# Second layernorm folded into centred weights and a factor on y; the residual x2 formed by one vector operation from PSUM

## The chip, the cores and the metric

The kernel runs on one core of a Trainium2 chip. The metric is the device time in microseconds (us), less being better. Engines are named as in the profile: PE is TensorE (PEld its weight loads), DVE is VectorE, ACT is ScalarE, POOL is GpSimd, SP is SyncE, which issues the DMAs here.

## The reference

A gated block on 64 batches of a 128 x 256 array: cross attention, then a feed-forward net whose output is turned into spike counts. Cut to what matters:

```python
x = x + tanh(g_xattn) * attention(layernorm(x), ctx)      # 8 heads of 16, rotary on half of each head
n = (x - mean(x)) / sqrt(var(x) + 1e-5)                    # second layernorm, over the 256 columns
h = square(relu(n @ W_fc.T))                               # 256 -> 1024
y = h @ W_proj.T                                           # 1024 -> 256
for _ in range(5):                                         # the spikes
    reset = mem > 1; mem = 0.9 * mem + y - reset; spikes += mem > 1
out = x + tanh(g_ffn) * spikes / 5
```

The first layernorm, of the attention's input, is not touched. The number of spikes is a step function of y alone, so the kernel counts how many of five thresholds y exceeds.

## The kernel before

The 64 batches are worked off as 32 units of two. A unit's arrays are 128 channels by 2 x 256 = 512 columns. Each unit passes through stages some iterations apart: loading and the first layernorm three iterations ahead of the scores, the q and k projections and the rotary part two ahead, the row maxima one ahead, then scores and exponentials, the sum of v products, the output projection one iteration behind and the feed-forward net two behind, the spike counts three behind. So in a middle iteration six or seven units are in work at once.

What runs when is written out by hand. `SCHEDULE` (line 104) gives each step a slot; an iteration has 64 slots, and every engine's program is the list of its own steps in the order of slots. Each engine works its list strictly in order, and semaphores join the lists. No planner changes that order. A slot is a place in an order and no time.

PSUM has eight banks: two for scores, two for row maxima, `u_bank`, `y_bank`, and `ga` and `gb`, which many small products share. `ga` holds in turn the q projection, the v projection, the output projection (`wo`), the transposes ahead of the feed-forward net (`turn`) and half of its first products. Whoever empties `ga` lets PE write the next product into it.

The part that the change touches, for a unit, in order:

- PE `project_out` (line 789) forms `wo` times the attention output `on` in `ga`. ACT (line 542) turns it into `attn`, with the gate as scale and a bias. POOL (line 438) adds the residual `xr` to `attn`, which gives `x2`.
- DVE computes mean and variance of x2 (`statistics`, line 606), POOL the inverse deviation `rs2` (`inverse_deviation`, line 394, two small operations), DVE the normalised `xn2` (`normalize`, line 617, two operations of 256 columns).
- PE transposes `xn2` into `ga` (`turn`, line 795), ACT copies it as `xh` (line 529), DVE forms the rest `xl` (line 709), and PE multiplies both with `wfc` (`first_product`), then after relu and square with `wproj` (`second_product`) into `y_bank`. ACT copies `y_bank` to `y_sb` (line 525). DVE counts the thresholds: `cnt`, five operations, and `fo`, the output (lines 624 to 644).

Other operations that the text speaks of: `turned` (DVE, line 687, two halves), `scaled` (POOL, line 266) and their sum (POOL, line 275) are the rotary part of a later unit; they start when ACT has emptied q from `ga` (line 496) and k from `gb` (line 500). ACT (lines 510 and 514) and POOL (lines 280 and 285) then cut q and k into bfloat16 parts. `mx` (DVE, line 674) are the 16 row maxima of a unit, each from a bank that PE fills at line 825. `hid_lo` (POOL, line 405) is the low half of the hidden layer, four per unit. At the start of the program DVE splits `wfc` into a high and a low half (`split`, line 599); the raw `wfc` lies in the tile `probs`, which ACT may fill with exponentials only later.

Of the kernel before, what the change touches and what calls it, by code (L numbers as in the profile page):

```python
# [56 lines left out]
class Unit:  # L57


    def __init__(self, r, k):  # L60
        self.r, self.k = r, k
        self.par = k % 2
        self.fixed = isinstance(r, int)

    def exists(self):
        return not self.fixed or 0 <= 2 * self.r + self.k < UNITS

    def number(self):
        return 2 * self.r + self.k

    def count(self, per, plus):

        n = 2 * per * self.r + (per * self.k + plus)
        return min(n, per * UNITS) if self.fixed else n

    def pair_count(self, per, plus):

        n = per * self.r + (per * (self.k // 2) + plus)
        return n


def wait(eng, sem, value):

    if isinstance(value, int) and value <= 0:
        return
    eng.wait_ge(sem, value)


def wait_apart(eng, sem, value, met):


    if isinstance(value, int):
        wait(eng, sem, value)
        return
    value = eng.snap(value)
    eng.wait_ge(met, 16)
    eng.wait_ge(sem, value)

# [13 lines left out]
    "attn": [63], "xh": [17], "relu": [41, 41, 45, 52], "square": [41, 44, 51, 64],  # L112
# [4 lines left out]
    "recip": [23], "stats2": [4], "norm2": [12], "xl": [19], "count": [26, 27, 31, 44, 46, 60],  # L117
# [5 lines left out]
def due(at, s, ahead, step, n=0):  # L123

    slot = SCHEDULE[step][n]
    u = at(ahead - slot // SLOTS)
    return u if slot % SLOTS == s and u.exists() else None


def build(nc, x, ctx_in, gx, gf, wq, wk, wv, wo, bq, bk, bv, bo, wfc, wproj, cos, sin, eye, out,  # L130
# [7 lines left out]
    with ctx:  # L138
# [9 lines left out]
        def sem(name):  # L148
# [5 lines left out]
        wv_sb, wo_sb = sb("wv_sb", [C, C]), sb("wo_sb", [C, C])  # L154
        eye_sb = sb("eye_sb", [128, 128])
# [20 lines left out]
        st2, mv2, ve2, rs2 = (sb("st2", [128, NB, 6]), sb("mv2", [128, NB, 2]),  # L176
                              sb("ve2", [128, NB]), sb("rs2", [128, NB]))
# [16 lines left out]
        attn = sb("attn", [128, W])  # L194
        xn2 = sb("xn2", [128, NB, T])
# [23 lines left out]
        st2_done, mv2_done, ve2_done, rs2_done, xn2_done = (  # L219
# [19 lines left out]
        stored = [sem("stored0"), sem("stored1")]  # L239

        def iterations(eng, body, once=lambda i: None):

            def at(r, k):
# [717 lines left out]
```

## Time and profile before

| | |
|---|---|
| time, median of 3 runs | 1000.24 us (997.94 to 1000.66) |
| the profiled execution | 997.97 us, of which its span, first to last instruction, is 996.2 us |
| PE, PEld busy | 897.6 us (90%), 693.0 us (70%) |
| DVE busy | 822.0 us (83%) |
| ACT busy | 722.0 us (72%) |
| POOL busy | 700.7 us (70%) |
| mean granted PE clock | 0.982 of full speed |
| DMA | 40.6% of the 16 engines' span |

The times of single rows lie within the span of 996.2 us; launch and end add 1.8 us. The profile's chain of waits, which follows the work that ended last back to what released it, gives DVE 31% of the span, POOL 20%, PE 17%, "issue" (waits for nothing that is recorded) 15% and ACT 10%. A busy PE is not PE at its peak: its matmuls overlap, and their ends are modelled. An engine that is busy for 83% may still be what all others wait for, if its idle time lies in one place of each iteration; this is read from the timeline of one iteration, not from the totals.

In the timeline rows below, the columns are: start in us from the span's start, duration in us (of all operations that the row merges), engine, line, operation, output<-inputs, shapes, count, and in brackets the idle time of the engine just before, with what ended it.

### The profile page before, as it was taken

The numbers are of one execution on the slowest core, as the hardware profiler recorded it, in microseconds if no ns is written. First come the engines' busy times: TensorE is split into PE (matmuls) and PEld (weight loads), VectorE is DVE, ScalarE is ACT, GpSimd is POOL, SyncE is SP. The second block draws the span as 40 slices with busy tenths as digits, with TensorE's granted clock in tenths as the row PEclk, the third lists the DMA queues.
The fourth block names the chain that finished last, engine by engine and source line by source line (L and its number), as shares of the span: only waits on it lengthen the run. The fifth ranks groups of instructions, "written<-read, shape, count | busy, mean of one in ns | idle before, by whom it ended". The sixth has DMA issues, their size and how long they took to land.

```text
span 996.2 us, 22160 instructions
## 1 busy us (share of the span) xinstructions
PE 897.6 (90%) x7874; PEld 693.0 (70%) x7874; DVE 822.0 (83%) x1453; ACT 722.0 (72%) x1283; POOL 700.7 (70%) x485
## 2 busy tenths in 40 slices
PE   1687999999999999999999999999999999999986
PEld 0243677777777777777777777777777777777766
DVE  4898798888889888888988888899888888986524
ACT  2256877777877787787778778877877787776763
POOL 1546778777777877777787777778777777872343
PEclk9779999999999999999999999999999999999999
DMA  5434444344434534443444444335444433533110
GB/s 152 111 97 125 115 119 124 104 120 113 105 103 114 130 101 118 111 116 99 109 130 106 115 122 114 94 103 130 112 111 124 110 97 101 128 94 92 44 47 22
DMA packets 168642, 106.57 MB, mean 107 GB/s; under 512 B 25590, under 2 KB 160086, under 8 KB 168534
## 3 DMA queue, kind: packets, MB, share of 16 engines
q1 hardware_dynamic: 168534, 105.17, 40.6%
q8 instruction: 63, 1.03, 0.5%
q14 instruction: 45, 0.37, 0.1%
HBM read 36.11 MB, written 8.91 MB: 45 GB/s over the span
## 4 chain that ended last, share of the span: by engine, by line
DVE 31%; POOL 20%; PE 17%; issue 15%; ACT 10%; SPq 3%; DMA 1%; POOLq 0%; ACTq 0%; DVEq 0%
DVE cnt L635 13%; DVE mx L674 11%; POOL hid_lo L405 6%; POOL qk L275 6%; PE u_bank L852 4%; PE score L837 3%; PE max L825 3%; POOL x L438 2%; POOL scaled L266 2%; PE y_bank L890 2%; POOL rs L399 2%; DVE st L608 2%; ACT xh L529 2%; ACT xn_hi L491 2%; ACT hidden L472 2%
## 5 line engine op out<-in xcount | busy, mean ns | idle before, releaser
L550 ACT ACTIVATE probs<-score 128x512 f32<-128x512 f32 x512 | 289.6, 594 | 102.1 <-PE score L837 102.1
L674 DVE TENSOR_REDUCE mx<-max 128x2 f32<-128x512 f32 x512 | 331.0, 681 | 28.4 <-PE max L825 26.8
L405 POOL TENSOR_TENSOR hid_lo<-hidden,hid_hi 128x512 fp32r<-128x512 f32 x128 | 200.8, 1569 | 158.7 <-ACT hid_hi L478 157.9
L825 PE MATMUL max<-stack 96*128 96x256 bf16 x1024 | 198.1, 281 | 31.1 <-DVE mx L674 30.6
L837 PE MATMUL score<-stack 99*128 99x256 bf16 x1024 | 176.6, 275 | 1.4 <-DMA stack<-mparts 1.4
L890 PE MATMUL y_bank<-wproj_hi,hid_hi 128*128 128x256 f32 x512 | 169.4, 331 | 0.0
L687 DVE TENSOR_TENSOR turned<-qk,sin_sb 32x1024 f32<-32x1024 f32 x64 | 96.9, 1515 | 70.1 <-ACT qk L496 69.0
L635 DVE SCALAR_TENSOR_TENSOR cnt<-y_sb,cnt 128x512 f32<-128x512 f32 x128 | 146.1, 1142 | 0.5
L890 PE MATMUL y_bank<-wproj_hi,hid_lo 128*128 128x256 f32 x512 | 143.3, 280 | 0.0
L890 PE MATMUL y_bank<-wproj_lo,hid_hi 128*128 128x256 f32 x512 | 142.9, 279 | 0.0
L825 PEld LDWEIGHTS max<-stack 96*128 96x128 bf16 x1024 | 74.0, 99 | 98.8 <-DVE mx L674 60.3
L852 PE MATMUL u_bank<-probs,vp 128*32 128x256 f32 x2048 | 137.5, 386 | 0.0
L266 POOL TENSOR_TENSOR scaled<-qk,cos_sb 64x1024 f32<-64x1024 f32 x31 | 104.8, 3381 | 18.2 <-ACT qk L496 18.1
L837 PEld LDWEIGHTS score<-stack 99*128 99x128 bf16 x1024 | 94.4, 98 | 26.1 <-issue 9.1
L890 PEld LDWEIGHTS y_bank<-wproj_hi,hid_hi 128*128 128x128 f32 x512 | 96.7, 189 | 11.9 <-issue 8.6
L890 PEld LDWEIGHTS y_bank<-wproj_hi,hid_lo 128*128 128x128 f32 x512 | 97.2, 190 | 8.8 <-issue 7.7
L890 PEld LDWEIGHTS y_bank<-wproj_lo,hid_hi 128*128 128x128 f32 x512 | 96.4, 188 | 0.0
L280 POOL TENSOR_TENSOR qk<-qk,parts 128x1024 f32<-128x1024 f32 x31 | 66.4, 2144 | 36.2 <-ACT parts L510 36.2
L852 PEld LDWEIGHTS u_bank<-probs,vp 128*32 128x32 f32 x2048 | 53.5, 109 | 47.1 <-issue 21.2
L472 ACT ACTIVATE hidden<-hidden 128x512 f32<-128x512 f32 x128 | 80.5, 629 | 1.0
L478 ACT ACTIVATE hid_hi<-hidden 128x512 fp32r<-128x512 f32 x128 | 80.2, 626 | 0.1
L285 POOL TENSOR_TENSOR parts<-qk,parts 128x1024 bf16<-128x1024 f32 x31 | 66.7, 2150 | 17.4 <-ACT parts L514 17.4
(92 smaller groups left out, 1926.7 us busy)
## 6 DMA issues: line engine op xcount, KB each, us to landing
stack<-parts SPq DMA_DIRECT2D x384, 128.0 KB, 2.5
xa<-in_x SPq DMA_DIRECT2D x32, 256.0 KB, 3.8
ca<-in_ctx SPq DMA_DIRECT2D x32, 256.0 KB, 3.7
xr<-in_x SPq DMA_DIRECT2D x32, 256.0 KB, 2.8
oc<-usb SPq DMA_DIRECT2D x128, 64.0 KB, 2.4
rec<-scratch SPq DMA_DIRECT2D x128, 64.0 KB, 2.2
out<-fo SPq DMA_DIRECT2D x32, 256.0 KB, 2.3
sums<-usb SPq DMA_DIRECT2D x128, 4.0 KB, 2.1
```

The costliest lines, as they stand in the source:

```text
L266: arith.tensor_tensor(scaled[:, :, :].rearrange("p n (b t) -> p (n b) t", b=NB), qk[u.par][0:H * ROT, :, :].rearrange("p n (b t) -> p (n b ...
L405: nc.gpsimd.tensor_tensor(hid_lo[:, f, :, :], hid[f % 2], hid_hi[:, f, :, :].bitcast(F32), ALU.subtract).then_inc(lo_done, 1)
L472: nc.scalar.activation(hid[f % 2], relu[f % 2], ACT.Square).then_inc(hid_done, 1)
L478: nc.scalar.activation(hid_hi[:, f, :, :], hid[f % 2], ACT.Copy).then_inc(hi_done, 1)
L550: nc.scalar.activation(probs[:, n % 8, :, :], score_bank[n % 2][:, :].rearrange("p (n t) -> p n t", n=2), ACT.Exp, scale=1.0 / D ** 0.5).t ...
L635: nc.vector.scalar_tensor_tensor(out=cnt[n % 2][:, :], in0=y, scalar=thresholds[n], in1=cnt[(n - 1) % 2][:, :], op0=ALU.is_gt, op1=ALU.add ...
L674: nc.vector.tensor_reduce(mx[u.par][:, :, n // H, n % H], max_bank[n % 2][:, :].rearrange("p (n t) -> p n t", n=2), AX.X, ALU.max, negate= ...
L687: nc.vector.tensor_tensor(turned[dst:dst + half, :, :].rearrange("p n (b t) -> p (n b) t", b=NB), qk[u.par][src:src + half, :, :].rearrang ...
L825: last = nc.tensor.matmul(max_bank[n % 2][:, half * T:(half + 1) * T], q[0:KROWS, half * 128:half * 128 + 128], k[0:KROWS, :], start=True, ...
L837: last = nc.tensor.matmul(score_bank[n % 2][:, half * T:(half + 1) * T], k[0:KROWS + 3, half * 128:half * 128 + 128], q[0:KROWS + 3, :], s ...
L852: last = nc.tensor.matmul(u_bank[32 * j:32 * j + 32, top * T:(top + 1) * T], vp[u.par][:, 2 * b + half, 4 * top + j, :], probs[:, (4 * g + ...
L890: last = nc.tensor.matmul(y_bank[:, b * T:(b + 1) * T], hh[:, f, half, b * C:(b + 1) * C], w[:, 2 * f + half, :], start=(f == 0 and half = ...
```

## The change

1. **x2.** The gate is multiplied into the weights once (`wo_gated`), and `x2 = (ga + bias_o) + xr` is one DVE operation that reads PSUM. `attn` on ACT and the addition on POOL go. PE's next product into `ga` (the q projection) now waits for this DVE operation, where it waited for ACT's `attn`.
2. **The normalisation.** Positive homogeneity is used: y of n is y of (x - mean) divided by the variance. The mean is removed by centring `wfc` over its 256 inputs at the start of the program: PE multiplies it with a constant 1/256 matrix into the score banks, and DVE subtracts, four operations. PE transposes x2 itself, without waiting for statistics. DVE computes the inverse variance `iv2` in two operations on 128 x 2 values, and ACT applies it as scale when it copies y, in two operations of 256 columns where there was one of 512. `xn2` on DVE and `rs2` on POOL go.
3. **Waits.** The rules for who may write `ga` and `gb` next are written by a helper, `take`; waits for constants move to their first use, among them ACT's wait for the split of `wfc`, which now stands ahead of the first exponential.

The table loses `attn` and `rs2`, x2 moves from slot 72 to 67, and `norm2` becomes `inverse2` in the same slot 12. The diff, cut to its core:

```diff
-    "rope": [24], "rest1": [24], "part3": [25], "gated": [60], "x2": [72], "rs2": [19],
+    "rope": [24], "rest1": [24], "part3": [25], "gated": [60], "x2": [67],
...
+def take(eng, held, sem, value):
+    if held:
+        wait(eng, *held)
+    held[:] = sem, value
...
 POOL
-                    if u := due(at, s, -1, "x2"):
-                        wait(pool, attn_out, u.count(1, 1))
-                        wait(pool, xr_in[u.par], u.pair_count(16, 16))
-                        wait(pool, fo_done, u.count(1, -1))
-                        nc.gpsimd.tensor_tensor(
-                            x2[u.par][:, :, :], xr[u.par][:, :, :],
-                            attn[:, :].rearrange("p (b t) -> p b t", b=NB), ALU.add
-                        ).then_inc(x2_done, 1)
-                    if u := due(at, s, -2, "rs2"):
-                        inverse_deviation(u, mv2, ve2, rs2, mv2_done, ve2_done, rs2_done, xn2_done)
...
 ACT
-                if i == -1:
-                    act.wait_ge(s_split, 2)
...
-                        nc.scalar.activation(y_sb[:, :], y_bank[:, :], ACT.Copy).then_inc(y_out, 1)
+                        wait(act, iv2_done, u.count(1, 1))
+                        for b in range(NB):
+                            last = nc.scalar.activation(y_sb[:, b * T:(b + 1) * T], y_bank[:, b * T:(b + 1) * T],
+                                                        ACT.Copy, scale=iv2[u.par][:, b:b + 1])
+                        last.then_inc(y_out, 1)
...
-                    if u := due(at, s, -1, "attn"):
-                        wait(act, wo_mm, u.count(1, 1))
-                        wait(act, x2_done, u.count(1, 0))
-                        nc.scalar.activation(attn[:, :], ga[:, :], ACT.Identity,
-                                             scale=gate_x[:, :], bias=bias_o[:, :]).then_inc(attn_out, 1)
...
+                            if u.k == 0 and n == 0:
+                                act.wait_ge(s_split, 2)
...
 DVE
+                    nc.vector.tensor_scalar(wo_gated[:, :], wo_sb[:, :], gate_x[:, :], None, ALU.mult
+                                            ).then_inc(s_wo, 1)
...
                 if i == -1:
+                    dve.wait_ge(s_mean, 1)
+                    for n in range(2):
+                        for f in range(2):
+                            cols = wfc_sb[:, n, f * 512:(f + 1) * 512]
+                            nc.vector.tensor_tensor(cols, cols, score_bank[f][:, :], ALU.subtract
+                                                    ).then_inc(s_centred, 1)
+                    dve.wait_ge(s_centred, 4)
                     split(wfc_sb, wfc_hi, wfc_lo, 0)
...
+                    if u := due(i, s, -1, "x2"):
+                        wait(dve, wo_mm, u.count(1, 1))
...
+                        wait(dve, xr_in[u.par], u.pair_count(16, 16))
+                        wait(dve, fo_done, u.count(1, -1))
+                        wait(dve, xt_mm, u.count(1, -1))
+                        nc.vector.scalar_tensor_tensor(
+                            out=x2[u.par][:, :, :], in0=ga[:, :].rearrange("p (b t) -> p b t", b=NB),
+                            scalar=bias_o[:, :], in1=xr[u.par][:, :, :], op0=ALU.add, op1=ALU.add
+                        ).then_inc(x2_done, 1)
...
-                    if u := due(at, s, -2, "norm2"):
-                        wait(dve, xt_mm, u.count(1, 0))
-                        normalize(u, xn2, x2[u.par], mv2, rs2, rs2_done, xn2_done)
+                    if u := due(i, s, -2, "inverse2"):
+                        wait(dve, mv2_done, u.count(1, 1))
+                        wait(dve, iv2_done, u.count(1, 0))
+                        wait(dve, y_out, u.count(1, -1))
+                        nc.vector.tensor_scalar(ve2[:, :], mv2[:, :, 1], EPS, None, ALU.add).then_inc(ve2_done, 1)
+                        wait(dve, ve2_done, u.count(1, 1))
+                        nc.vector.reciprocal(iv2[u.par][:, :], ve2[:, :]).then_inc(iv2_done, 1)
...
 PE
                 if i == -1:
+                    pe.wait_ge(s_ffn, 32)
+                    pe.wait_ge(s_const, 4)
+                    for f in range(2):
+                        for n in range(2):
+                            last = nc.tensor.matmul(score_bank[f][:, :], mean_sb[:, :],
+                                                    wfc_sb[:, n, f * 512:(f + 1) * 512],
+                                                    start=(n == 0), stop=(n == 1))
+                    last.then_inc(s_mean, 1)
...
             def project_q(u):
                 wait(pe, xn_lo_done, u.count(1, 1))
-                wait(pe, attn_out, other(u, -4).count(1, 1))
...
+                take(pe, in_ga, q_out, u.count(1, 1))
...
             def project_out(u):
+                take(pe, in_ga, x2_done, u.count(1, 1))
-                nc.tensor.matmul(ga[:, :], wo_sb[:, :], on[:, :], start=True, stop=True).then_inc(wo_mm, 1)
+                nc.tensor.matmul(ga[:, :], wo_gated[:, :], on[:, :], start=True, stop=True).then_inc(wo_mm, 1)
...
             def turn(u):
-                wait(pe, xn2_done, u.count(1, 1))
+                wait(pe, x2_done, u.count(1, 1))
+                take(pe, in_ga, xl_done, u.count(1, 1))
```

How the programs of two engines read before and after. On DVE, a middle iteration, from the end of one unit's spike count (`fo`) to the end of another's normalisation. Before:

```order
L640 SCALAR_TENSOR_TENSOR fo1<-cnt0,gates,x21 128x512
L687 TENSOR_TENSOR turned<-qk1,sin_sb 32x1024
L608 BN_STATS st2<-x21 128x6 x2
...
L687 TENSOR_TENSOR turned<-qk1,sin_sb 32x1024
L674 TENSOR_REDUCE mx0<-max1 128x2
L674 TENSOR_REDUCE mx0<-max0 128x2
L674 TENSOR_REDUCE mx0<-max1 128x2
L674 TENSOR_REDUCE mx0<-max0 128x2
L620 TENSOR_SCALAR xn2<-x21,mv2,rs2 128x256 x2
L674 TENSOR_REDUCE mx0<-max1 128x2
L674 TENSOR_REDUCE mx0<-max0 128x2
L709 TENSOR_TENSOR xl1<-ga,xh1 128x512
```

After, the same stretch (the digits at the ends of names are buffer numbers):

```order
L633 SCALAR_TENSOR_TENSOR fo1<-cnt0,gates,x21 128x512
L700 SCALAR_TENSOR_TENSOR x21<-ga,bias_o,xr1 128x512
L680 TENSOR_TENSOR turned<-qk1,sin_sb 32x1024
L599 BN_STATS st2<-x21 128x6 x2
...
L680 TENSOR_TENSOR turned<-qk1,sin_sb 32x1024
L667 TENSOR_REDUCE mx0<-max1 128x2
L667 TENSOR_REDUCE mx0<-max0 128x2
L667 TENSOR_REDUCE mx0<-max1 128x2
L667 TENSOR_REDUCE mx0<-max0 128x2
L712 TENSOR_SCALAR ve2<-mv2 128x2
L714 RECIPROCAL iv21<-ve2 128x2
L667 TENSOR_REDUCE mx0<-max1 128x2
```

The x2 operation has come in between `fo` and the first `turned`, and two operations on 128 x 2 values stand where two on 128 x 256 stood; nothing else on DVE has moved.

On POOL, the same iteration, around the rotary part. Before:

```order
L405 TENSOR_TENSOR hid_lo<-hidden,hid_hi 128x512
L438 TENSOR_TENSOR x21<-xr1,attn 128x512
L266 TENSOR_TENSOR scaled<-qk1,cos_sb 64x1024
L405 TENSOR_TENSOR hid_lo<-hidden,hid_hi 128x512
L397 TENSOR_TENSOR ve2<-mv2,eps_sb 128x2
L399 TENSOR_TENSOR rs2<-ve2,minus_half 128x2
L275 TENSOR_TENSOR qk1<-scaled,turned 64x1024
L280 TENSOR_TENSOR qk1<-qk1,parts 128x1024
```

After:

```order
L401 TENSOR_TENSOR hid_lo<-hidden,hid_hi 128x512
L261 TENSOR_TENSOR scaled<-qk1,cos_sb 64x1024
L401 TENSOR_TENSOR hid_lo<-hidden,hid_hi 128x512
L270 TENSOR_TENSOR qk1<-scaled,turned 64x1024
L275 TENSOR_TENSOR qk1<-qk1,parts 128x1024
```

Three operations per unit have gone, one ahead of `scaled` and two ahead of the rotary sum; the rest stands in the same order.

On PE, the start of the program, where the first unit's row maxima end. After:

```order
L826 MATMUL max0<-stack0 128x256 x2
L754 MATMUL score0<-probs,mean_sb 128x512 x2
L754 MATMUL score1<-probs,mean_sb 128x512 x2
L826 MATMUL max1<-stack0 128x256 x2
L814 MATMUL gb<-eye_sb,mx0 16x128 x2
L764 MATMUL gb<-ca_hi,wqk_hi 128x512
```

The four products with the constant matrix stand between the fifteenth and the sixteenth row maximum of the first unit; before, these two maxima followed each other. In the rest of PE's program nothing has moved. SP's order is unchanged.

## Rows read from the trace of the kernel before

**Rows 1.** Stretches: PE, PEld, DVE, ACT, POOL busy us (count), granted clock, DMA.
```profile
479.90:508.83 28.93, 27.37 (x246) 21.50 (x246) 25.37 (x46) 22.43 (x40) 22.36 (x16) 1.00 0.45 112
```

**Rows 2.** Timeline of DVE, middle of the program.
```profile
482.00 0.69 DVE L709 TENSOR_TENSOR xl<-ga,xh 128x512 fp32r<-128x512 f32 x1 [0.42 <-ACT xh L529]
...
496.90 0.73 DVE L640 SCALAR_TENSOR_TENSOR fo<-cnt,gates,x 128x512 f32<-128x512 f32 x1
499.81 1.30 DVE L687 TENSOR_TENSOR turned<-qk,sin_sb 32x1024 f32<-32x1024 f32 x1 [2.18 <-ACT qk L496]
...
506.43 1.29 DVE L674 TENSOR_REDUCE mx<-max 128x2 f32<-128x512 f32 x2 [0.67 <-PE max L825]
507.63 1.68 DVE L620 TENSOR_SCALAR xn<-x,mv,rs 128x256 f32<-128x256 f32 x2
...
510.93 0.69 DVE L709 TENSOR_TENSOR xl<-ga,xh 128x512 fp32r<-128x512 f32 x1 [0.42 <-ACT xh L529]
...
514.80 2.31 DVE L635 SCALAR_TENSOR_TENSOR cnt<-y_sb,cnt 128x512 f32<-128x512 f32 x1
```

**Rows 3.** Timeline of POOL, same stretch.
```profile
498.75 1.28 POOL L438 TENSOR_TENSOR x<-xr,attn 128x512 f32<-128x512 f32 x1
500.00 3.36 POOL L266 TENSOR_TENSOR scaled<-qk,cos_sb 64x1024 f32<-64x1024 f32 x1
503.32 2.26 POOL L405 TENSOR_TENSOR hid_lo<-hidden,hid_hi 128x512 fp32r<-128x512 f32 x1
...
506.48 2.36 POOL L275 TENSOR_TENSOR qk<-scaled,turned 64x1024 f32<-64x1024 f32 x1
510.00 2.15 POOL L280 TENSOR_TENSOR qk<-qk,parts 128x1024 f32<-128x1024 f32 x1 [1.17 <-ACT parts L510]
...
514.42 2.14 POOL L285 TENSOR_TENSOR parts<-qk,parts 128x1024 bf16<-128x1024 f32 x1 [0.51 <-ACT parts L514]
```

**Rows 4.** Timeline of ACT, same stretch.
```profile
496.98 0.78 ACT L542 ACTIVATE attn<-ga,bias_o,gate_x 128x512 f32<-128x512 f32 x1
...
499.09 0.69 ACT L496 ACTIVATE qk<-ga,bq_sb 128x512 f32<-128x512 f32 x1 [0.24 <-PE ga L760]
...
508.87 1.06 ACT L510 ACTIVATE parts<-qk 128x1024 bf16<-128x1024 f32 x1 [1.62 <-POOL qk L275]
...
511.26 0.61 ACT L525 ACTIVATE y_sb<-y_bank 128x512 f32<-128x512 f32 x1
512.31 1.09 ACT L550 ACTIVATE probs<-score 128x512 f32<-128x512 f32 x2 [0.44 <-PE score L837]
```

**Rows 5.** Timeline of PE, same stretch.
```profile
494.99 1.02 PE L793 MATMUL ga<-on,wo_sb 128*128 128x512 f32 x2
...
498.10 0.48 PE L760 MATMUL ga<-xn_hi,wqk_hi 128*128 128x512 f32 x1
...
509.37 0.66 PE L804 MATMUL ga<-eye_sb,xn 128*128 128x128 f32 x4 [0.94 <-DVE xn L620]
```

**Rows 6.** Timeline of DVE, the first and the last xl of the regular part.
```profile
107.77 0.69 DVE L709 TENSOR_TENSOR xl<-ga,xh 128x512 fp32r<-128x512 f32 x1 [0.42 <-ACT xh L529]
...
887.10 0.69 DVE L709 TENSOR_TENSOR xl<-ga,xh 128x512 fp32r<-128x512 f32 x1 [0.42 <-ACT xh L529]
```

**Rows 7.** Timeline of DVE, start of the program.
```profile
45.60 0.69 DVE L674 TENSOR_REDUCE mx<-max 128x2 f32<-128x512 f32 x1 [0.17 <-PE max L825]
...
54.00 1.21 DVE L687 TENSOR_TENSOR turned<-qk,sin_sb 32x1024 f32<-32x1024 f32 x1 [1.33 <-ACT qk L496]
...
55.85 2.66 DVE L687 TENSOR_TENSOR turned<-qk,sin_sb 32x1024 f32<-32x1024 f32 x1
```

**Rows 8.** Timeline of POOL, start of the program.
```profile
54.04 3.38 POOL L266 TENSOR_TENSOR scaled<-qk,cos_sb 64x1024 f32<-64x1024 f32 x1 [8.76 <-ACT qk L496]
```

**Rows 9.** Stretch at the start, columns as in rows 1.
```profile
44.70:52.90 8.20, 6.06 (x19) 2.82 (x18) 7.62 (x12) 0.83 (x2) 0.58 (x1) 0.50 0.50 122
```

**Rows 10.** Timeline of PE, end of the program.
```profile
974.98 0.66 PE L804 MATMUL ga<-eye_sb,xn 128*128 128x128 f32 x4 [0.30 <-DVE xn L620]
```

More of the change, by code:

```diff
@@ L57, with __init__, ahead @@
 class Unit:
-    def __init__(self, r, k):
-        self.r, self.k = r, k
+    def __init__(self, k):
+        self.k = k
         self.par = k % 2
[L63 to L69, printed above, removed]
+    def ahead(self, n):
+        return Unit(self.k + n)
     def count(self, per, plus):
-        n = 2 * per * self.r + (per * self.k + plus)
-        return min(n, per * UNITS) if self.fixed else n
+        return min(per * self.k + plus, per * UNITS)
     def pair_count(self, per, plus):
-        n = per * self.r + (per * (self.k // 2) + plus)
-        return n
+        return per * (self.k // 2) + plus
 def wait(eng, sem, value):
[L84 to L97, printed above, removed]
+    if value > 0:
+        eng.wait_ge(sem, value)
+def take(eng, held, sem, value):
+    if held:
+        wait(eng, *held)
+    held[:] = sem, value
 SLOTS = 64
@@ L120, with place, due @@
 }
[L123 to L127, printed above, removed]
+EDGE = 4
+FIRST = {
+}
+LAST = {
+}
+def place(k, ahead, step, n):
+    slot = (k - ahead) * SLOTS + SCHEDULE[step][n]
+    if k < EDGE and step in FIRST:
+        slot += FIRST[step][k]
+    if k >= UNITS - EDGE and step in LAST:
+        slot += LAST[step][k - UNITS + EDGE]
+    return slot
+def due(i, s, ahead, step, n=0):
+    k = i + ahead - SCHEDULE[step][n] // SLOTS
+    for k in (k, *range(EDGE), *range(UNITS - EDGE, UNITS)):
+        if 0 <= k < UNITS and place(k, ahead, step, n) == i * SLOTS + s:
+            return Unit(k)
+    return None
 def build(nc, x, ctx_in, gx, gf, wq, wk, wv, wo, bq, bk, bv, bo, wfc, wproj, cos, sin, eye, out,
@@ L241, in iterations @@
         def iterations(eng, body, once=lambda i: None):
-            def at(r, k):
-                return lambda ahead: Unit(r, k + ahead)
-            first, last = LAG // 2 + 2, (UNITS - LEAD) // 2 - 1
-            for i in range(-LEAD, 2 * first):
-                body(at(0, i))
+            for i in range(-LEAD, UNITS + LAG):
+                body(i)
                 once(i)
-            for i in range(2 * first, 2 * (last + 1)):
-                body(at(0, i))
-            for i in range(2 * (last + 1), UNITS + LAG):
-                body(at(0, i))
         def vector_splits(u):
-            return u.fixed and u.number() == 0
+            return u.k == 0
         def scale_qk(eng, arith, u):
@@ L505, in body @@
                         wait(act, k_out, u.count(1, 1))
-                        other = Unit(u.r, u.k - 1)
+                        other = u.ahead(-1)
                         for b in range(NB):
@@ L648, in max_parts @@
                 wait(dve, mt_mm, u.count(1, 1))
-                other = Unit(u.r, u.k - 1)
+                other = u.ahead(-1)
                 wait(dve, m_stacked[other.par], other.pair_count(48, 48))
@@ L772, in project_k @@
                 wait(pe, ca_lo_done, u.count(1, 1))
-                wait(pe, mr_done, other(u, -2).count(1, 1))
-                wait_peeled(u, k_out, other(u, -1).count(1, 1))
+                take(pe, in_gb, k_out, u.count(1, 1))
                 project(gb, 1, ca_hi, ca_lo).then_inc(k_mm, 1)
@@ L809, in turn_max @@
                 wait(pe, max_done, u.count(ITEMS, ITEMS))
-                wait(pe, relu_done, other(u, -3).count(FCH, 3))
-                wait_peeled(u, k_out, other(u, 1).count(1, 1))
+                if u.k == 0:
+                    pe.wait_ge(s_w, 16 * 5)
+                take(pe, in_gb, mr_done, u.count(1, 1))
                 for half in range(2):
```

230 lines of the change are left out of this document (111 added, 119 removed).

## The prediction

> **What bounds the kernel now.** The totals don't tell: PE is busy for 90% of the span and DVE for 83%, and neither waits for one thing only. I read the timeline of one iteration instead. The start of `xl` on DVE comes at 482.00 and again at 510.93 us [rows 2], 28.93 us apart, and from the first at 107.77 to 887.10 [rows 6] there are 779.33 us, which is 27 such periods to within 2 us. So three quarters of the run are one period repeated, and what the change does to it counts 27-fold.
>
> Next I followed who ends whose waiting inside a period. DVE works without a gap from `xl` at 482.00 to the end of `fo` at 496.90 + 0.73 = 497.63, then idles 2.18 us until ACT has emptied the q projection (`turned`, 499.81). POOL works from 498.75 to 508.84 without a wait: residual addition, `scaled`, `hid_lo`, 0.90 us of `rs2`, rotary sum [rows 3]. ACT then waits 1.62 us for that sum, cuts the first parts at 508.87 and only then copies `xh` [rows 4]; DVE's next `xl` waits for `xh`. That is a closed loop:
>
> - DVE from xl to the end of fo: 15.63 us
> - on to ACT's q copy at 499.09 and DVE's `turned` at 499.81: 2.18
> - `scaled` until 503.36: 3.55
> - `hid_lo` until 503.32 + 2.26 = 505.58: 2.22
> - ve2 and rs2 until the sum's start at 506.48: 0.90
> - the sum until 508.84: 2.36
> - ACT, then xl at 510.93: 2.09
>
> Together 28.93. A second path lies close by: DVE's normalisation of x2 ends at 507.63 + 1.68 = 509.31, and PE, which had idled 0.94 us, transposes at 509.37 [rows 5]. Both have to get shorter if the period is to. PE itself is busy 27.37 of 28.93 us [rows 1], so it has 1.56 us to spare per period.
>
> **The change, part by part, in the period.**
>
> *The normalisation goes off PE's way.* The transposes now want only x2, formed 8 us earlier. PE's 0.94 us of waiting ends. On DVE 1.68 us become two operations on two columns: between nothing and the 0.90 that POOL's two take on such columns; I take 0.3. They stand ahead of two reductions and `xl`. DVE reaches `xl` at 506.43 + 1.20 + 0.3 + 1.2 = 509.1 in the old clock, 1.8 us ahead of its old start, so they cost nothing; if that cover were gone they would cost their 0.3.
>
> *POOL loses rs2 and the residual addition.* rs2 stands in the loop: -0.90. The addition (1.28 us) ended at 500.03, 0.22 after q was ready. With it gone `scaled` starts with q's copy, but not in peace: at 54.00 and 54.04 [rows 7, 8], where both start free, DVE's `turned` comes first by 0.04 and `scaled` takes 3.38, ending 3.42 after `turned` began. Now it is 3.55: -0.13.
>
> The row of 506.48 shows why I look at such starts. Operations with two SBUF inputs on DVE and POOL exclude each other: `cnt` at 514.80 takes 2.31 us where `fo`, of the same shape, takes 0.73, and ends half a microsecond after POOL's operation of 514.42 + 2.14 [rows 2, 3]. `xl`, one input of which is in PSUM, runs 0.69 us at 510.93 in the middle of POOL's operation of 510.00 to 512.15. The new x2 has the same kinds of operands as `xl`: I take 0.70, between `xl` and `fo` (0.69 and 0.73). The upper bound is for the case that it must wait like `cnt`: below, as a rival.
>
> The Trainium skill, page SBUF — State Buffer, "Who interferes with whom", says that the pair of ports shared by DVE and GpSimd is an exclusive lock, and that a tensor_tensor contends when both inputs lie in SBUF. By that rule x2 is free of POOL, which the `xl` rows agree with. By the same rule the small tensor_scalar of `inverse2` may need the lock and would wait for the rotary sum.
>
> *x2 comes onto the loop.* PE had started q at 498.10 [rows 5], after ACT's `attn` (496.98 + 0.78 [rows 4]). Now q waits for x2, and x2 for `fo`, which stands ahead of it on DVE; `wo` is done at 496.01 and decides nothing. The wait is queued in front of everything else on PE. So: `fo` ends 497.63; 0.10 for the gap between dependent operations and three further waits (from the sum's end at 508.84 to ACT's start at 508.87 it is 0.03; bounds 0.03 and 0.3); x2 0.70; PE starts 0.06 later, as from 509.31 to 509.37: 498.49, or 0.39 late. q's copy and `turned` move with it: +0.39 (bounds 0.2 and 0.8).
>
> *ACT.* `attn` goes (0.78), but the q copy waits for PE anyway. The two halves of y take more than the one operation at 511.26: between nothing and 0.6 more. Behind them ACT idles 0.44 for a score [rows 4]; I take 0.3, hidden. Uncovered, it would move the next parts by up to 0.2.
>
> The loop after: 15.63 + 2.57 + 3.42 + 2.22 + 2.36 - 0.04 + 2.09 = 28.25, where 0.04 is the overlap of POOL's successive operations. Gain 0.68 us. The other path: PE reaches the transposes after its maxima at 509.37 - 0.94 + 0.39 = 508.8, 0.55 before its old time, and DVE's `xl` needs 0.68: the copy `xh` is queued on ACT behind the parts and is ready with 0.3 to spare. PE would be busy 27.37 of 28.25. Over 27 periods 18.4, and the segment ahead of the first `xl`, where the delay of x2 falls into a gap, gives 1.0 more: **-19.4**.
>
> **The start.** Four products with the constant matrix come between two maxima. One fp32 product of 512 columns takes 1.02 us at full clock, 0.9 in a row (`wo` at 494.99, two overlapping parts [rows 5]). At 44.7 to 52.9 us the granted clock is 0.50, the 1.2 GHz level [rows 9]: four take 3.6 at one level and 7.2 at the other. They run without a gap, so the clock may rise on the way: I take 5.5. They can start at 44.7, 0.3 before the sixteenth maximum did, so DVE's reduction of 45.60 is 5.2 late. Everything of DVE is in order behind it. Then four subtractions from PSUM, 0.6 each after the first (two reductions in a row take 1.29 [rows 2]): +2.5. DVE had idled 1.33 ahead of `turned` at 54.00 [rows 7]; that cover is used up, so the first `turned` is 5.2 + 2.5 - 1.3 = 6.4 late. The second, which took 2.66 because of `scaled`, takes 1.2 [rows 7]: ACT's q copy no longer waits for the split, and `scaled` is long done. **+4.9**, bounds 3.0 and 6.6. That DVE is behind here isn't made up later: row maxima, parts and SP's list of transfers follow one another until the first regular period.
>
> **The end.** The last transposes wait 0.30 [rows 10]; that goes, and y's two halves, now on the path, give it back: 0.
>
> Sum: 997.97 - 19.4 + 4.9 = 983.5 against the profiled execution. Its time is 2.3 below the median of 1000.24. A median of the changed kernel may stand as far above: I predict 985.5.
>
> **Rivals.**
>
> 1. *x2 has to wait for POOL* (slower). POOL runs `hid_lo` until 498.75. If an operation of three operands needs the shared way even with one in PSUM, x2 starts then, ends 499.45, and q starts at 499.5, 1.4 late instead of 0.4. The period becomes 29.3, 27 x 0.34 = +9, with the start +14: about 1013. It turns from gain to loss once x2 ends 0.5 us later than I take. For it: no such operation reads PSUM in this trace. Against: the four `xl` rows, 0.69 each.
> 2. *POOL gets ahead of `turned`* (slower). Both are let go by the same q copy. If `scaled` goes first, `turned` waits 2.15, the reductions behind it are late by as much, PE's maxima too, and the gain of the period is eaten; the start stays: about 1004. Against it: the 0.04 at 54.00.
> 3. *Another wait takes over at half way*, PE above all, with 0.9 us of slack left in a period in which it waits at three places: gain 9.7 instead of 19.4: 995.
> 4. *x2 isn't late*: `fo` and its like run earlier because POOL's idle spots move. Then 1.07 per period, -29 + 4.9: 975.
> 5. *The lock turns over in our favour*: POOL's parts at 514.42 start 0.38 before `cnt` at 514.80. If ACT's halves of y push them behind it, `cnt` takes some 0.7 instead of 2.31: 1.6 x 27 = 43 more, 942. It needs halves that cost 0.44 + 0.38 more than one operation.
>
> That the change doesn't do what it says isn't one: the order shows the operations gone and nothing else moved.
>
> **Chances.** Forecast 0.58, its own range 978 to 992; rival 1 0.08, 2 0.08, 3 0.12, 4 0.10, 5 0.04. The range leaves out rival 5, rival 1 and the edges: 973 to 1004. Within 0.3% (997.2 to 1003.2) is no change to this measurement: parts of 2 and 3, 0.06. Slower: rival 1, most of 2, 0.13. Faster 0.81.
>
> **What would show it.** The distance of successive `xl` starts: 28.2 to 28.3, not 28.9. x2 0.69 to 0.75 us, and PE waiting 0.3 to 0.5 for it ahead of q. No wait of PE ahead of the transposes. The rotary sum starting as `hid_lo` ends. `turned` 1.1 to 1.2 and before `scaled`. The first `xl` at 107.8 + 3 to 5. I am wrong if x2 takes over 1.2 us, if `scaled` starts first, if `cnt` changes its 2.31, or if the first `xl` has moved less than 2 or more than 7.

## Result: 993.6 us, less than half of the forecast gain

The changed kernel takes 993.63 us (median of 7, 989.45 to 994.50) against 1000.24: a ratio of 0.9935, 95% interval 0.9922 to 0.9949. It is faster, by 0.65%, which is 6.6 us where 14.7 were forecast. The profiled execution spans 990.8 us; before it was 996.2. The forecast had the profiled execution at 983.5; it took 992.65. So 9.1 us are to be found. Of the seven executions, the two with the highest mean granted PE clock (0.989 and 0.990) took 989.45 and 991.54 us, the other five (0.969 to 0.981) 992.65 to 994.50, so what one profile shows behind a fall of the clock may lie some us off in another.

The page of the profile after, its first part, has busy time by engine:

```profile
PE 905.7 (91%) x7882; PEld 700.2 (71%) x7882; DVE 809.6 (82%) x1490; ACT 709.2 (72%) x1283; POOL 634.2 (64%) x390
```

POOL lost 67 us of work and ACT 13, and the time hardly follows: again the totals do not tell. The starts of `xl` on DVE cut the run into three pieces. These are the first and the last regular one after the change, to be compared with [rows 6]:

```profile
114.89 0.69 DVE L717 TENSOR_TENSOR xl<-ga,xh 128x512 fp32r<-128x512 f32 x1 [0.61 <-ACT xh L515]
...
883.05 0.69 DVE L717 TENSOR_TENSOR xl<-ga,xh 128x512 fp32r<-128x512 f32 x1 [0.61 <-ACT xh L515]
```

| piece | before | after | difference | forecast |
|---|---|---|---|---|
| until the first xl | 107.77 | 114.89 | +7.12 | +3.9 |
| 27 periods | 779.33 | 768.16 | -11.17 | -18.4 |
| from the last regular xl to the span's end | 109.1 | 107.75 | -1.35 | 0 |

The +3.9 in the last column is the forecast's +4.9 for the start less the 1.0 that it gave back ahead of the first `xl`. Of the 27 periods 25 are 28.50 us long, one is 28.85, and the first is 26.82 (26.98 before); 28.25 was forecast.

**One period after.** First the stretch from one `xl` to the next, with the columns of [rows 1] (span; busy time of PE, PEld, DVE, ACT and POOL; granted clock; DMA share and GB/s):

```profile
483.71:512.20 28.49, 27.50 (x251) 21.66 (x246) 24.58 (x46) 22.03 (x41) 20.34 (x13) 1.00 0.45 118
```

Now DVE in this stretch, to be compared with [rows 2]:

```profile
483.71 0.69 DVE L717 TENSOR_TENSOR xl<-ga,xh 128x512 fp32r<-128x512 f32 x1 [0.61 <-ACT xh L515]
...
498.57 0.73 DVE L633 SCALAR_TENSOR_TENSOR fo<-cnt,gates,x 128x512 f32<-128x512 f32 x1
499.51 0.75 DVE L700 SCALAR_TENSOR_TENSOR x<-ga,bias_o,xr 128x512 f32<-128x512 f32 x1 [0.21 <-DVE fo L633]
502.10 1.21 DVE L680 TENSOR_TENSOR turned<-qk,sin_sb 32x1024 f32<-32x1024 f32 x1 [1.83 <-ACT qk L478]
...
509.90 0.24 DVE L712 TENSOR_SCALAR ve<-mv 128x2 f32<-128x2 f32 x1
510.17 0.17 DVE L714 RECIPROCAL iv<-ve 128x2 f32<-128x2 f32 x1
...
512.20 0.69 DVE L717 TENSOR_TENSOR xl<-ga,xh 128x512 fp32r<-128x512 f32 x1 [0.61 <-ACT xh L515]
...
516.07 2.15 DVE L626 SCALAR_TENSOR_TENSOR cnt<-y_sb,cnt 128x512 f32<-128x512 f32 x1
```

POOL, to be compared with [rows 3]:

```profile
498.83 1.62 POOL L401 TENSOR_TENSOR hid_lo<-hidden,hid_hi 128x512 fp32r<-128x512 f32 x1 [3.12 <-ACT hid_hi L460]
502.14 3.40 POOL L261 TENSOR_TENSOR scaled<-qk,cos_sb 64x1024 f32<-64x1024 f32 x1 [1.69 <-ACT qk L478]
505.51 2.27 POOL L401 TENSOR_TENSOR hid_lo<-hidden,hid_hi 128x512 fp32r<-128x512 f32 x1
507.74 2.36 POOL L270 TENSOR_TENSOR qk<-scaled,turned 64x1024 f32<-64x1024 f32 x1
...
515.54 2.14 POOL L280 TENSOR_TENSOR parts<-qk,parts 128x1024 bf16<-128x1024 f32 x1 [0.35 <-ACT parts L496]
```

PE and ACT, to be compared with [rows 5] and [rows 4]:

```profile
500.41 0.47 PE L764 MATMUL ga<-xn_hi,wqk_hi 128*128 128x512 f32 x1 [0.40 <-DVE x L700]
...
510.54 0.60 PE L804 MATMUL ga<-eye_sb,x 128*128 128x128 f32 x4
```

```profile
510.14 1.06 ACT L492 ACTIVATE parts<-qk 128x1024 bf16<-128x1024 f32 x1 [0.62 <-POOL qk L270]
...
512.53 0.85 ACT L509 ACTIVATE y_sb<-y_bank,iv 128x256 f32<-128x256 f32 x2
```

The rows show the forecast loop link by link. PE stands 0.40 us ahead of q and is let go by x2; nothing stands ahead of the transposes; the rotary sum follows `hid_lo` at once, where 0.90 lay between them. The loop is now: 15.59 from `xl` to the end of `fo`, 0.21 + 0.75 + 0.15 to q's start, 1.69 to `turned`, 5.64 to the sum's start, 2.36, and 2.10 to `xl`: 28.49.

**The start after.** PE, DVE and POOL, to be compared with [rows 7] and [rows 8]:

```profile
44.51 5.96 PE L754 MATMUL score<-probs,mean_sb 128*128 128x512 f32 x8
```

```profile
50.72 0.69 DVE L667 TENSOR_REDUCE mx<-max 128x2 f32<-128x512 f32 x1 [5.28 <-PE max L826]
...
54.12 2.46 DVE L583 TENSOR_TENSOR probs<-probs,score 128x512 f32<-128x512 f32 x4
56.61 2.82 DVE L592 CAST wfc_hi<-probs 128x2048 fp32r<-128x2048 f32 x1
59.47 2.29 DVE L594 TENSOR_TENSOR wfc_lo<-probs,wfc_hi 128x2048 fp32r<-128x2048 f32 x1
61.79 1.21 DVE L680 TENSOR_TENSOR turned<-qk,sin_sb 32x1024 f32<-32x1024 f32 x1
...
64.88 2.09 DVE L667 TENSOR_REDUCE mx<-max 128x2 f32<-128x512 f32 x3
```

```profile
56.01 2.34 POOL L261 TENSOR_TENSOR scaled<-qk,cos_sb 64x1024 f32<-64x1024 f32 x1 [10.70 <-ACT qk L478]
```

The same stretch of DVE in the kernel before, with the cast and the row maximum that is used below:

```profile
49.13 1.21 DVE L601 CAST wfc_hi<-probs 128x2048 fp32r<-128x2048 f32 x1
...
58.54 2.09 DVE L674 TENSOR_REDUCE mx<-max 128x2 f32<-128x512 f32 x3
```

The weights' cast takes 2.82 us, where it took 1.21. POOL's `scaled` started 0.6 ahead of it and takes 2.34, where it took 3.38 beside `turned`, and the cast ends 1.08 after `scaled` does: this is as if it had stood still meanwhile. The prediction had not seen this. The change moves ACT's wait for the split to the first exponential, so ACT copies q at 55.24 already, ahead of the cast, and that lets POOL go.

### The profile page after: what moved, and what is told of

Same layout as the page of the kernel before. It is cut to its first block, busy times and chain, and to the rows that moved or that the text cites. A ratio compares the mean times of both kernels' runs of the same rounds, so it can differ in the third digit from the quotient of the medians.

```text
span 990.8 us, 21972 instructions
## 1 busy us (share of the span) xinstructions
PE 905.7 (91%) x7882; PEld 700.2 (71%) x7882; DVE 809.6 (82%) x1490; ACT 709.2 (72%) x1283; POOL 634.2 (64%) x390
## 4 chain that ended last, share of the span: by engine, by line
DVE 31%; POOL 20%; PE 18%; issue 15%; ACT 9%; SPq 3%; DMA 1%; ACTq 0%; POOLq 0%; DVEq 0%
DVE cnt L626 12%; DVE mx L667 11%; POOL scaled L261 9%; POOL qk L270 6%; PE u_bank L859 4%; POOL hid_lo L401 4%; PE max L826 3%; PE score L842 3%; PE y_bank L895 3%; ACT qk L482 2%; DVE st L599 2%; ACT xn_hi L473 2%; ACT xh L515 2%; ACT probs L533 2%; ACT hid_hi L460 1%
## 5 line engine op out<-in xcount | busy, mean ns | idle before, releaser
L626 DVE SCALAR_TENSOR_TENSOR cnt<-y_sb,cnt 128x512 f32<-128x512 f32 x128 | 143.3, 1120 | 0.5
L680 DVE TENSOR_TENSOR turned<-qk,sin_sb 32x1024 f32<-32x1024 f32 x64 | 92.7, 1449 | 58.3 <-ACT qk L478 57.2
L270 POOL TENSOR_TENSOR qk<-scaled,turned 64x1024 f32<-64x1024 f32 x31 | 73.1, 2359 | 12.2 <-DVE turned L680 12.2
```

Of the source, the lines that this page charges most:

```text
L270: arith.tensor_tensor(qk[u.par][0:H * ROT, :, :], scaled[:, :, :], turned[:, :, :], ALU.add).then_inc(rope_done, 1)
L626: nc.vector.scalar_tensor_tensor(out=cnt[n % 2][:, :], in0=y, scalar=thresholds[n], in1=cnt[(n - 1) % 2][:, :], op0=ALU.is_gt, op1=ALU.add ...
L680: nc.vector.tensor_tensor(turned[dst:dst + half, :, :].rearrange("p n (b t) -> p (n b) t", b=NB), qk[u.par][src:src + half, :, :].rearrang ...
```

## Experiments

All kernels are the changed one with the edits shown, cut to their core. Times are medians; period and first `xl` are from one profiled execution each. The kernel before, run beside them, took 998.7 to 998.9 us, where it took 1000.24 beside the changed kernel. So a difference from the changed kernel is uncertain by some 1.5 us; the ratios are to the kernel before as run beside each.

**Which part gains and which loses.** The first kernel keeps the new normalisation and forms x2 as before; the second keeps the new x2 and normalises as before, without centring.

```diff
-    "x2": [67]                    (one DVE operation from PSUM, gated weights)
+    "x2": [72], "attn": [63]      (ACT: bias and gate; POOL: addition; q waits for attn)
```

> The changed kernel, but x2 is formed as before (attn on ACT, addition on POOL, ungated weights); the normalisation part and the start stay changed. Theory A (the fold of the normalisation gives the gain of a period, x2 on DVE takes part of it back because the q projection then waits for it): without that wait the distance of successive xl starts is 28.93 - 0.90 (rs2 off POOL) = 28.0 to 28.1, shorter than the changed kernel's 28.50; the start is as late as in the changed kernel (first xl at 114 to 115.5); time about 980 to 984. Rival B (the gain comes from x2 having left ACT and POOL, the normalisation gives nothing once PE's wait ahead of the transposes is covered elsewhere): period 28.8 to 28.9, time about 1003 to 1006.

Measured: 975.47 us (974.45 to 977.27), ratio 0.9774 (0.9752 to 0.9795). The period is 27.85, the first `xl` at 113.01: both, and the time, are lower than I had expected.

```diff
-    "inverse2": [12]              (iv2 as scale of ACT's y copy; PE transposes x2; centring)
+    "norm2": [12], "rs2": [19]    (POOL: rs2; DVE: xn2; PE transposes xn2; no centring)
```

> The changed kernel, but the second normalisation is as before (rs2 on POOL, xn2 on DVE, transposes of xn2, y copied in one operation, wfc not centred, no products with the mean matrix); x2 is the one DVE operation from PSUM. Theory A: the period gets longer than in the kernel before, by what the q projection is late (0.6) less 0.1 for scaled starting without the addition ahead of it: 29.3 to 29.5, time about 1010 to 1016. Rival B: period 28.5, time 988.

Measured: 1011.91 us (1009.84 to 1015.33), ratio 1.0139 (1.0113 to 1.0165). The period is 29.47, the first `xl` at 106.76. In the DVE timeline of this kernel x2 stands as it does in the changed one:

```profile
502.23 0.73 DVE L624 SCALAR_TENSOR_TENSOR fo<-cnt,gates,x 128x512 f32<-128x512 f32 x1
503.18 0.75 DVE L691 SCALAR_TENSOR_TENSOR x<-ga,bias_o,xr 128x512 f32<-128x512 f32 x1 [0.21 <-DVE fo L624]
```

So the two parts pull against each other: the normalisation takes 1.08 us off each period, the new x2 adds 0.53. Together they would make -0.55, and -0.43 is what the changed kernel has. The normalisation's 1.08 is more than the 0.90 of `rs2` that was expected: 0.91 lies between `turned` and the sum's end, and 0.17 between `xl` and the end of `fo` (15.46 for 15.63). DVE of the normalisation part alone:

```profile
491.13 1.31 DVE L697 TENSOR_TENSOR turned<-qk,sin_sb 32x1024 f32<-32x1024 f32 x1 [2.17 <-ACT qk L488]
...
501.34 0.69 DVE L723 TENSOR_TENSOR xl<-ga,xh 128x512 fp32r<-128x512 f32 x1 [0.68 <-ACT xh L525]
...
505.22 2.04 DVE L643 SCALAR_TENSOR_TENSOR cnt<-y_sb,cnt 128x512 f32<-128x512 f32 x1
```

and POOL:

```profile
504.57 2.14 POOL L281 TENSOR_TENSOR parts<-qk,parts 128x1024 bf16<-128x1024 f32 x1 [0.24 <-ACT parts L506]
```

POOL's last parts start 0.65 ahead of `cnt`, where it was 0.38 [rows 2, 3], so `cnt` is held up for 0.27 less: 2.04 instead of 2.31. This is enough for the 0.17; in the changed kernel `cnt` takes 2.15, which is most of the 0.12 by which the two parts do not quite add. That is the exclusion of the two engines working a little in the change's favour. The Trainium skill, page SBUF — State Buffer, "Who interferes with whom", has it that whichever engine issues first keeps the shared ports for its whole instruction; these two pairs of rows agree.

**What the new x2 costs: its place or its work?** x2 goes ahead of `fo`, with three buffers so that it need not wait for the `fo` of the unit before. A second kernel leaves it behind `fo` and only frees it of waiting for `fo`.

```diff
-    "x2": [67]
+    "x2": [60]
-        x2 = two("x2", ...)                  ; x2[u.par]
+        x2 = [sb(f"x2{i}", ...) for i in range(3)] ; x2[u.k % 3]
-                        wait(dve, fo_done, u.count(1, -1))
+                        wait(dve, fo_done, u.count(1, -2))
```

> The changed kernel with x2 placed ahead of fo on DVE (slot 60 instead of 67) and three buffers for x2, so that it needn't wait for the transposes of the unit before. Everything else as changed, the start too. Theory A (x2 costs the loop only because it stands behind fo and q waits for it): x2 starts as soon as the output product is done, about 2 us earlier, PE finds it done ahead of q, and q starts 0.6 earlier behind its own work; fo is 0.75 later, still ahead of turned. The period falls from 28.50 to the 27.85 of the kernel with the normalisation alone, 27 x 0.6 = 16 to 18 less than the changed kernel: 974 to 979. Rival B (it is the 0.75 us of work on DVE that costs, wherever it stands): the period stays at 28.4 to 28.5 and the time at 990 to 994. Rival C (PE becomes the bound as soon as q is in time): period 28.1 to 28.3, time 982 to 989.

Measured: 975.33 us (974.73 to 976.82), ratio 0.9766 (0.9751 to 0.9781), period 27.86. DVE in it:

```profile
490.75 0.73 DVE L700 SCALAR_TENSOR_TENSOR x<-ga,bias_o,xr 128x512 f32<-128x512 f32 x1
491.42 1.44 DVE L633 SCALAR_TENSOR_TENSOR fo<-cnt,gates,x 128x512 f32<-128x512 f32 x1
493.65 1.22 DVE L680 TENSOR_TENSOR turned<-qk,sin_sb 32x1024 f32<-32x1024 f32 x1 [0.79 <-ACT qk L478]
```

and PE, which now waits for nothing ahead of q:

```profile
491.95 0.48 PE L764 MATMUL ga<-xn_hi,wqk_hi 128*128 128x512 f32 x1
```

The work on DVE is the same, and `fo` even takes twice its time, since POOL's `hid_lo` of 491.02 came first; DVE still idles 0.79 ahead of `turned`. It was the place and the wait that goes with it, not the work. Rivals B and C of this run fall: with q in time the period is that of the normalisation alone, and PE, busy 27.3 of 27.87 us, does not stop it at 28.1.

The second kernel has the slot 67 and the rest of the diff above.

> The changed kernel with three buffers for x2, and x2 still behind fo on DVE (slot 67), but with its wait on fo now for the fo of one unit earlier. In the changed kernel x2 starts 0.21 after fo has ended. Theory A (the gap is the price of waiting for the operation just ahead on the same engine: fo's end has to be signalled and seen): without that wait x2 starts as fo ends or up to 0.06 before, q starts 0.2 to 0.27 earlier, the period falls from 28.50 to 28.23 to 28.30 (close to the 28.25 that was forecast), 27 x 0.24 = 5 to 7 less: time 984 to 990. Rival B (the gap is the price of four waits ahead of one instruction, whatever they are for): the gap stays at 0.15 to 0.21, the period at 28.45 to 28.50, the time at 991 to 995.

Measured: 985.14 us (982.17 to 986.34), ratio 0.9861 (0.9835 to 0.9887), period 28.20.

```profile
495.01 0.73 DVE L633 SCALAR_TENSOR_TENSOR fo<-cnt,gates,x 128x512 f32<-128x512 f32 x1
495.68 0.73 DVE L700 SCALAR_TENSOR_TENSOR x<-ga,bias_o,xr 128x512 f32<-128x512 f32 x1
```

x2 has as many waits as before, but none for the operation just ahead of it: the gap of 0.21 is gone, and x2 even starts 0.06 before `fo` ends. The period falls by 0.30, slightly more than I had expected. The gap was the price of that one wait, not of the number of waits. Of the 0.64 that x2 ahead of `fo` gives back per period, 0.30 is thus the wait for `fo`, and the other 0.34 is the place.

**What the centring costs, and where.** The first kernel leaves the four products and the four subtractions out (its mean is not removed), the second moves them: the products behind the first q projection, the subtractions behind the gates at 28 us.

```diff
-                if i == -1:      (ahead of the maxima's transposes, at 44.5 us)
-                    ... four mean products
+                (after the product for bias_v, at 18.7 us)
+                    ... four mean products
```

> The changed kernel without the four products with the mean matrix and the four subtractions from wfc (so the mean is not removed from the weights); everything else the same. Theory A (the products and subtractions are what makes the start late): the first xl comes at 108 to 109.5 instead of 114.9, the period stays 28.50, time 5.5 to 7 us less than the changed kernel's, 987. Rival C (the start is late for the moved waits, by which scaled gets in front of the split of wfc): the first xl stays at 111 or later, time at most 4 us less.

Measured: 985.71 us (983.88 to 986.08), ratio 0.9870 (0.9852 to 0.9887); first `xl` at 108.44, period 28.50.

> The changed kernel with the four products with the mean matrix moved to PE's idle time after the first q projection (PE idle from 12.7 to 26.3 us) and the four subtractions on DVE right after the gate operations at 28.5 us. All of the computation is there. Theory A: they cost 0.6 us there (DVE's first turned of the second unit waits 1.9 us anyway, the subtractions take 2.5): the first xl at 108 to 110, time 5 to 6.5 us less than the changed kernel's. Rival C as for the kernel without centring: first xl at 111 or later.

Measured: 986.37 us (984.68 to 988.51), ratio 0.9881 (0.9860 to 0.9902); first `xl` at 106.16, period 28.50. The products and subtractions are all there. The first `xl` is 1.8 us earlier than the earliest I had expected. PE in this kernel:

```profile
18.73 5.18 PE L753 MATMUL score<-probs,mean_sb 128*128 128x512 f32 x8 [6.12 <-DMA hidden<-in_wproj]
```

and DVE:

```profile
28.52 2.47 DVE L582 TENSOR_TENSOR probs<-probs,score 128x512 f32<-128x512 f32 x4
31.02 2.52 DVE L680 TENSOR_TENSOR turned<-qk,sin_sb 32x1024 f32<-32x1024 f32 x1
```

The same work costs 6 to 7 us at the place the change gave it (993.63 against 986.37, or 5.8 if each is taken against the kernel before run beside it; the spans differ by 6.8) and nothing that the runs can tell where PE had been waiting for weights anyway: 986.37 is level with the 985.71 of the kernel that has no centring.

**The wait that moved.** ACT waits for the split ahead of its iteration -1 again, as in the kernel before.

```diff
+                if i == -1:
+                    act.wait_ge(s_split, 2)
```

> The changed kernel with one wait put back where it was before the change: ACT waits for DVE's second cast of the weights (s_split) ahead of its iteration -1 and not only ahead of its first exponential. Theory A (the cast at 56.61 took 2.82 instead of 1.21 because POOL's scaled, let go early by ACT's q copy, held the shared way): the q copy comes after the cast again, the cast takes 1.2 to 1.3, the low part and the first turned start about 1.6 earlier, but the second turned runs together with scaled again and takes about 2.6 instead of 1.2. So the row maximum behind them starts within 0.5 of where it does now (64.88) and the first xl stays within 0.5 of 114.89; time 990 to 994. Rival B (a loss that the moved wait adds on top): the first xl comes 1.3 to 1.8 earlier, at 113.1 to 113.6, time 988 to 992. The period stays 28.50 by both.

Measured: 995.45 us (991.71 to 997.00), ratio 0.9964 (0.9947 to 0.9980); first `xl` at 118.27. DVE:

```profile
56.61 1.23 DVE L594 CAST wfc_hi<-probs 128x2048 fp32r<-128x2048 f32 x1
57.87 2.29 DVE L596 TENSOR_TENSOR wfc_lo<-probs,wfc_hi 128x2048 fp32r<-128x2048 f32 x1
61.49 1.21 DVE L682 TENSOR_TENSOR turned<-qk,sin_sb 32x1024 f32<-32x1024 f32 x1 [1.33 <-ACT qk L480]
...
63.34 2.66 DVE L682 TENSOR_TENSOR turned<-qk,sin_sb 32x1024 f32<-32x1024 f32 x1
66.03 2.09 DVE L669 TENSOR_REDUCE mx<-max 128x2 f32<-128x512 f32 x3
```

The cast is back at 1.23, so it was POOL's early `scaled` that held it. But the 1.33 of idle time and the 2.66 of the second `turned` are back too, and the row maximum comes 1.15 later than in the changed kernel, not within the 0.5 that I had allowed; the first `xl` comes 3.4 later. Both of my expectations for the first `xl` missed. Only 1.15 of the 3.4 is there at the row maximum; the rest comes later, where the granted clock of this execution lies at 0.50 to 0.69 between 65 and 80 us. The moved wait is a gain, but smaller by 1.6 at the row maximum than the two terms that hang on it in the prediction. The two medians, 995.45 and 993.63, have overlapping ranges; against the kernel before run beside each they are 3.3 and 6.6 us faster.

**Do the two cures add?** The normalisation alone with early centring, and the whole change with early centring and x2 ahead of `fo`.

> The normalisation part alone (x2 formed as before: bias and gate on ACT, addition on POOL), with the mean products moved into PE's idle time behind the first q projection and the subtractions to 28 us on DVE. If the two effects add, as the theory has it (the loop is settled by whether q waits, the start by where the centring stands): period 27.85 as with the normalisation alone, first xl at 106 to 107, time 967 to 970. Rival (the start's delay is given back in part before the regular periods end, or the earlier start lengthens the first or last periods): 971 to 975.

Measured: 969.51 us (968.23 to 972.11), ratio 0.9709 (0.9689 to 0.9729); period 27.85, first `xl` at 108.40.

> The changed kernel with both moves: the centring early as in the kernel with early centring, and x2 ahead of fo with three buffers. Theory A (both moves add): 7 less than the kernel with x2 ahead of fo alone, 967 to 972, level with the normalisation part alone with early centring. If x2 ahead of fo doesn't help (rival B): 983 to 987, as with early centring alone.

Measured: 969.61 us (967.92 to 970.81), ratio 0.9703 (0.9684 to 0.9721); period 27.86, first `xl` at 108.95.

They add to within what the runs can tell: they are 2.9% and 3.0% faster than the kernel before, and some 2.3% faster than the changed one. The first `xl` was expected 1.4 to 2.4 us earlier in the first of them. Whether x2 is formed by ACT and POOL or by DVE ahead of `fo` makes no difference to the time, though the latter leaves POOL 45 us less to do (625.5 against 670.4 in the kernels with the late centring).

## Why the prediction was wrong

The sign held, and so did the wide range of 973 to 1004; the forecast's own 978 to 992 did not, and the gain was less than half. Two of the prediction's own signs of being wrong came: `cnt` changed its 2.31, to 2.15, and the first `xl` moved by 7.12, more than 7. The steps, in the prediction's order:

- *The normalisation goes off PE's way; POOL loses rs2 and the addition.* Right. From `turned` to the sum's end it was 9.03 and is 8.00, and -1.07 was forecast. x2 in time, as rival 4 would have it, was given 1.07 per period: the kernels in which q does not wait for the new x2 have 1.08 less. With x2 on ACT and POOL this agreement is partly luck: the addition is still there, so that its 0.13 is not won, and the shorter `cnt` stands in for it. PE stands before the transposes no longer.
- *x2 comes onto the loop: +0.39.* **This is the term that failed first.** It was mis-sized: q starts 16.70 after `xl` where it was 16.10, so 0.60 late. That q waits for x2 was foreseen, and the kernels with x2 ahead of or free of `fo` show it; the size came out larger. Of the 0.21 missing, 0.11 is the gap behind `fo` (0.21; taken 0.10, bounds 0.03 and 0.3), 0.05 is x2 itself (0.75; 0.70), 0.09 is PE's start (0.15; 0.06), less 0.04 that DVE reached the end of `fo` earlier. That was inside the bounds of 0.2 to 0.8. I had set the gap near the 0.03 of ACT behind POOL, another pair of engines, and not in the middle of its bounds. A few hundredths more lie in `scaled` and `hid_lo`. With the odd period of 28.85, whose cause I did not find, the 27 periods are 7.2 us longer than forecast: by far the largest part of the 9.1.
- *ACT.* Right: y's halves take 0.85 for 0.61, inside a gap. POOL's last parts still start ahead of `cnt`, by 0.53, so rival 5 did not come; `cnt` takes 2.15 for 2.31. The small tensor_scalar of `inverse2` at 509.90 ends 0.04 after the rotary sum; if it was held, it cost nothing, as DVE waits 0.61 for `xh` behind it.
- *The start: +4.9.* **This term failed too.** The products hold the reduction up by 5.12 (5.2 forecast), the subtractions take 2.46 (2.5), the 1.33 of idle time is gone, and the second `turned` takes 1.22: each was right in size. But the 1.33 was no cover that the delay used up: with the wait for the split put back it is there again, at 61.49, with DVE held up by the products just as in the changed kernel. It is the moved wait that removed it, so this term came right by luck. The cast's +1.61 was missed. I had priced the moved wait by what it frees, not by what it lets start: an engine let go earlier also collides earlier. With it the rows come out: 5.12 + 2.46 + 1.61 - 1.33 = 7.9 for `turned` (7.79 measured), less 1.44 = 6.4 for the maximum behind (6.34 measured).
- *The segment ahead of the first xl gives 1.0 more.* **Wrong**: from the row maximum to the first `xl` it was 49.23 us and is 50.01, so another 0.78 was lost. The prediction had given no sum for this term. The granted clock after, in stretches of this segment, with the columns of [rows 1]:

```profile
60.00:65.00 5.00, 1.34 (x6) 0.74 (x6) 4.91 (x5) 1.84 (x4) 0.01 (x1) 0.50 0.73 212
...
90.00:92.50 2.50, 2.50 (x20) 0.73 (x18) 2.35 (x8) 2.03 (x3) 1.33 (x2) 0.54 0.50 138
...
97.50:100.00 2.50, 2.50 (x19) 1.31 (x21) 1.81 (x4) 1.08 (x2) 2.35 (x3) 0.50 0.38 108
```

  PE, with 1.34 us of work in 5, is at the 1.2 GHz level at 60 to 65, and in two stretches between 90 and 100 too, where the kernel before ran at full clock. The other kernels tell more than this pair. With the new x2 and early centring the clock is 1.00 from 65 us on, and the segment takes 48.02 us: 1.2 less than before, near the 1.0 of the forecast. With the normalisation alone, at full clock from 70 us on, it takes 48.35. With the normalisation alone and early centring, so with the old x2, the clock falls to 0.50 at 85 to 87.5 and the segment takes 49.92; with the wait for the split put back, 52.24. So the new x2 alone does not make the segment longer, and it gets longer without it. The kernels in which the clock falls between 75 and 100 us have 49.9 us and more, which makes the clock the likely cause. It is not the only one: with x2 ahead of `fo` the clock holds from 70 us on, and the segment still takes 50.00; there PE's output product comes 1.45 later than with the normalisation alone, after POOL waited 2.22 for a transfer. What makes the clock fall in one kernel and not in the next was not found; these 1.8 us stay open.
- *The end: 0.* It is -1.35, and I had looked only at the last transposes. The cause is open: four kernels that differ only in the start (the changed one, without centring, with early centring, with the wait put back) take 107.75, 106.65, 109.28 and 109.63 us from the last regular `xl` to the end, so that a difference of 1.35 can come from nothing in this piece's code.

Rival 1 (x2 waits for POOL) is refuted by its own pair of rows: x2 ran 0.75 us at 499.51 in the middle of POOL's `hid_lo` of 498.83 to 500.45. Rival 2 as well: `turned` is ahead of `scaled` by 0.04, as at the start of the kernel before. Rival 3 gave 995, next to the measured 993.6, but for another reason: no other engine's wait stops the period half way, as the periods of 27.85 and 27.86 in four kernels show; the forecast loop just closed 0.25 later.

The sum again, with the measured terms: -11.2 for the periods, +7.1 for the start, -1.35 for the end: -5.4.

## What to carry to other kernels

Where a change puts an operation on the path of a repeated period, the gaps around it count as much as its duration: take them from the same engine and the same kind of wait, and put the operation ahead of whatever does not need to go first (here some 17 us for one slot number and one buffer). Work that is done once belongs where its engine waits for data: the same centring cost 6 to 7 us or nothing. And when a wait is moved, ask not only what it frees but which engine it lets start beside which other.

## What the runs showed of the hardware

- An operation on DVE that waits for the one just ahead of it started 0.21 us after that one's end (`fo` and x2), and 0.06 before its end once the wait was for an older one. Yet other pairs that depend on each other show 0.04 (the cast at 56.61 ends 59.43, `wfc_lo` starts 59.47). x2 has a further wait queued behind the one for `fo`; whether that makes the difference was not tried. It is one case in one loop, and no rule.
- A DVE cast from SBUF to SBUF of 128x2048 took 2.82 us when POOL's operation had started 0.6 earlier, and 1.21 to 1.23 otherwise. It has a single input, where the prediction had looked at operations with two. DVE's x2 with one input in PSUM was not held (0.75 beside POOL's 1.62).
- The eight partial fp32 products with the mean matrix, 512 columns each, took 5.96 us at a mean granted clock of 0.60 (44.51 to 50.47 us), near the 5.5 taken, and 5.18 at 1.00 with early centring.
